# Output projection as three products of high and low parts, and gate logits with the tokens stationary, in a one-core adaLN and mixture-of-experts kernel

### Which function is being tuned?

```python
h = _layernorm(x) * (1 + ca) + sa
qkv = h @ Wqkv_w.T + Wqkv_b                      # q, k, v: 32 heads of 8
ctx = (q @ k.T) @ v                              # no softmax
gh = (g - mean) * rsqrt(var + EPS) * gn_w + gn_b # group norm of ctx over a head and all tokens
x = x + ga * (gh @ out_w.T + out_b)              # the output projection
h = _layernorm(x) * (1 + cb) + sb
logits = h @ gate_w.T                            # the gate logits, 8 per token
routing_weights, selected = phi_routing(logits)  # two best experts and their weights
x = x + gb * sum_e(w_e * (silu(h @ w1[e].T) * (h @ w3[e].T)) @ w2[e].T)
```

### Which lines change?

The output projection takes `gT` and `owg` apart into high parts (`gTh`, `owgh`, rounded by ScalarE) and low parts (`gTl` on VectorE, `owgl` on GpSimd) and sums three products into banks 0 and 1 instead of 2 and 3. On GpSimd `owg` and `owgl` stand before the group norm. On ScalarE the passes over the context stand before the first norm of batch i+2. The gate logits take `h2T` as the stationary operand and come out with tokens on partitions.

```diff
 @@ TensorE
                 if nxt:
                     pe.wait_ge(xn_r, i + 2)
+                    wait(pe, x1_r, i * 2)
...
                 if old:
-                    for k in range(KH):
-                        hold(pe, h2T_r, (i - 2) * 2 + k + 1)
-                        mm = pe.matmul(ps[6][0:E, :], gate[:, k, :], h2T[:, k, :], start=(k == 0), stop=(k == KH - 1))
-                    mm.then_inc(lT_ps, 1)
+                    hold(pe, h2T_r, (i - 1) * 2)
+                    for j in range(NJ):
+                        for k in range(KH):
+                            mm = pe.matmul(ps[6][:, 256 + j * E:256 + (j + 1) * E], h2T[:, k, j * P:(j + 1) * P],
+                                           gate[:, k, :], start=(k == 0), stop=(k == KH - 1))
+                    mm.then_inc(l_ps, 1)
...
-                if old:
-                    hold(pe, lT_r, i - 1)
-                    for j in range(NJ):
-                        mm = pe.transpose(ps[6][:, 256 + j * E:256 + (j + 1) * E], lgT[:, j * P:(j + 1) * P],
-                                          C[0:E, CW["ident"][0]:CW["ident"][0] + E])
-                    mm.then_inc(l_ps, 1)
...
-                def project(n):
-                    for j in (2 * n, 2 * n + 1):
-                        o = ps[2 + n][:, j % 2 * D:(j % 2 + 1) * D]
-                        pe.matmul(o, both[:, :], gao[:, bass.ds(i, 1), :], start=True, stop=False)
+                def high_sums(j):
+                    o = ps[j // 2][:, j % 2 * D:(j % 2 + 1) * D]
+                    pe.matmul(o, both[:, :], gao[:, bass.ds(i, 1), :], start=True, stop=False)
+                    for w in (owgh, owgl):
                         for k in range(KH):
-                            mm = pe.matmul(o, gT[:, k, j * P:(j + 1) * P], owg[:, k, :], start=False, stop=(k == KH - 1))
-                    mm.then_inc(o_ps, 1)
+                            pe.matmul(o, gTh[:, k, j * P:(j + 1) * P], w[:, k, :], start=False, stop=False)
+                def low_sums(j):
+                    for k in range(KH):
+                        if j == 0:
+                            pe.wait_ge(gTl_r, i * 2 + k + 1)
+                        mm = pe.matmul(ps[j // 2][:, j % 2 * D:(j % 2 + 1) * D], gTl[:, k, j * P:(j + 1) * P],
+                                       owgh[:, k, :], start=False, stop=(k == KH - 1))
+                    return mm
                 if cur:
-                    pe.wait_ge(gT_r, i * 2 + 2)
-                    pe.wait_ge(owg_r, i + 1)
...
-                    project(0)
-                    project(1)
+                    pe.wait_ge(owl_r, i + 1)
+                    pe.wait_ge(gTh_r, i * 2 + 2)
+                    high_sums(0)
+                    high_sums(2)
+                    low_sums(0)
+                    low_sums(2)
+                    for j in (1, 3):
+                        high_sums(j)
+                        low_sums(j).then_inc(o_ps, 1)
 @@ ScalarE (keep_logits is gone; hT waits for l_ps instead)
+                if cur:
+                    act.wait_ge(owg_r, i + 1)
+                    act.activation(owgh[:, :, :], owg[:, :, :], ACT.Copy).then_inc(owh_r, 1)
                 if old and nxt:
                     exponents(i - 2)
                 if prv:
                     if nxt:
                         wait(act, scat, 16 + (i - 2) * 128)
                         second_norm(i - 1, q)
+                if cur:
+                    act.wait_ge(gn_r, i + 1)
+                    for dst, ready in ((gTh, gTh_r), (gT, gT_r)):
+                        for h in range(KH):
+                            act.activation(dst[:, h, :], ps[2 + h][:, :], ACT.Identity, bias=gns[:, 1, h:h + 1],
+                                           scale=gns[:, 0, h:h + 1]).then_inc(ready, 1)
                 if cur and nx2:
                     first_norm(i + 2)
...
-                if cur:
-                    act.wait_ge(gn_r, i + 1)
-                    for h in range(KH):
-                        act.activation(gT[:, h, :], ps[2 + h][:, :], ACT.Identity, bias=gns[:, 1, h:h + 1],
-                                       scale=gns[:, 0, h:h + 1]).then_inc(gT_r, 1)
 @@ VectorE
                     dve.tensor_tensor(h, h, modb[1 - q][:, 1:2, :].broadcast_to([P, NJ, D]), ALU.mult).then_inc(md_l, 1)
+                if cur:
+                    for h_ in range(KH):
+                        dve.wait_ge(gT_r, i * 2 + h_ + 1)
+                        dve.tensor_tensor(gTl[:, h_, :], gT[:, h_, :], gTh[:, h_, :].bitcast(F32), ALU.subtract).then_inc(gTl_r, 1)
                 if nxt:
                     dve.wait_ge(ktv_ps, i + 2)
 @@ GpSimd
                 if cur:
-                    group_norm(i)
                     hold(pool, mb_ld, i * 16 + 16)
+                    hold(pool, o_ps, i * 2)
                     pool.tensor_tensor(owg[:, :, :], ow, modb[q][:, 0:1, :].broadcast_to([P, KH, D]), ALU.mult)\
                         .then_inc(owg_r, 1)
+                    hold(pool, owh_r, i + 1)
+                    pool.tensor_tensor(owgl[:, :, :], owg[:, :, :], owgh[:, :, :].bitcast(F32), ALU.subtract).then_inc(owl_r, 1)
+                    group_norm(i)
```

More of the change, by code:

```diff
@@ L130, in adaln_moe_kernel @@
         whi = [sb("whi0", [P, NCH * WC], F32R), None]
+        with ExitStack() as late:
+            chunk0 = sb("chunk0", [P, WC], stack=late)
+            gTh = sb("gTh", [P, KH, S], F32R, stack=late)
+            gTl = sb("gTl", [P, KH, S], F32R, stack=late)
+            owgh = sb("owgh", [P, KH, D], F32R, stack=late)
+            owgl = sb("owgl", [P, KH, D], F32R, stack=late)
         wlo = [sb("wlo0", [P, NCH * WC], F32R), None]
@@ L156, in adaln_moe_kernel @@
         owg = sb("owg", [P, KH, D], stack=att)
-        lgT = sb("lgT", [E, S], stack=att)
+        dl = sb("dl", [P, 2, NJ, E], stack=att)
+        fc = sb("fc", [P, 2, NJ, E], stack=att)
+        un = sb("un", [P, 2, NJ, E], stack=att)
+        dc = sb("dc", [P, 2, NJ, E], stack=att)
+        ex = sb("ex", [P, 2, NJ, E], stack=att)
+        eu = sb("eu", [P, 2, NJ, E], stack=att)
+        oh = sb("oh", [P, 2, NJ, E], stack=att)
+        ssel = sb("ssel", [P, 2, NJ, E], stack=att)
         A1 = sb("A1", [P, sum(ATTP.values())], stack=att)
@@ L192, in adaln_moe_kernel @@
         ixf = sb("ixf", [P, 2, NJ], stack=att)
[L193 to L199, removed]
         sm = sb("sm", [P, 2 * NJ], stack=att)
@@ L206, in adaln_moe_kernel @@
         slf = sb("slf", [P, NJ, E], stack=att)
-        ssel = sb("ssel", [P, 2, NJ, E], stack=att)
         srow = sb("srow", [P, 2 * NJ], stack=att)
@@ L242, in adaln_moe_kernel @@
             sem(n) for n in ("t1_ps", "hT_r", "q_ps", "qT_r", "kv_ps", "kv_r", "ktv_ps", "bd_r"))
-        c_ps, cs_l, cs_r, g_ps, g_cp, gn_l, gn_r, gT_r, owg_r = (
-            sem(n) for n in ("c_ps", "cs_l", "cs_r", "g_ps", "g_cp", "gn_l", "gn_r", "gT_r", "owg_r"))
+        c_ps, cs_l, cs_r, g_ps, g_cp, gn_l, gn_r, gTh_r, gT_r, gTl_r, owg_r, owh_r, owl_r = (
+            sem(n) for n in ("c_ps", "cs_l", "cs_r", "g_ps", "g_cp", "gn_l", "gn_r", "gTh_r", "gT_r", "gTl_r", "owg_r", "owh_r", "owl_r"))
         gv_l, gv_r = sem("gv_l"), sem("gv_r")
@@ L247, in adaln_moe_kernel @@
         ln2_l, bn2, xn2_r, md_l, h2_r = (sem(n) for n in ("ln2_l", "bn2", "xn2_r", "md_l", "h2_r"))
-        t2_ps, h2T_r, lT_ps, lT_r, l_ps, ro_l, dc_r, ex_r, mk_r, r_ps, rp_l, sl_r, scat = (
-            sem(n) for n in ("t2_ps", "h2T_r", "lT_ps", "lT_r", "l_ps", "ro_l", "dc_r", "ex_r", "mk_r", "r_ps", "rp_l", "sl_r", "scat"))
+        t2_ps, h2T_r, l_ps, ro_l, dc_r, ex_r, mk_r, r_ps, rp_l, sl_r, scat = (
+            sem(n) for n in ("t2_ps", "h2T_r", "l_ps", "ro_l", "dc_r", "ex_r", "mk_r", "r_ps", "rp_l", "sl_r", "scat"))
         short_r = sem("short_r")
@@ L449, in step @@
                 if old:
-                    for k in range(KH):
-                        hold(pe, h2T_r, (i - 2) * 2 + k + 1)
-                        mm = pe.matmul(ps[6][0:E, :], gate[:, k, :], h2T[:, k, :], start=(k == 0), stop=(k == KH - 1))
-                    mm.then_inc(lT_ps, 1)
+                    hold(pe, h2T_r, (i - 1) * 2)
[4 more added lines that the diff above has]
+                    mm.then_inc(l_ps, 1)
                 if cur:
                     pe.wait_ge(qT_r, i * 2 + 2)
-                    wait(pe, x1_r, i * 2)
                     for h in range(KH):
                         pe.matmul(ps[2 + h][:, :], bd[:, h, :], qT[:, h, :], start=True, stop=True).then_inc(c_ps, 1)
-                if old:
-                    hold(pe, lT_r, i - 1)
-                    for j in range(NJ):
-                        mm = pe.transpose(ps[6][:, 256 + j * E:256 + (j + 1) * E], lgT[:, j * P:(j + 1) * P],
-                                          C[0:E, CW["ident"][0]:CW["ident"][0] + E])
-                    mm.then_inc(l_ps, 1)
                 if isinstance(i, int) and i == -1:
@@ L697, in step @@
                 last = not nxt
[L698 to L703, removed]
                 if nxt:
```

(4 more changed lines are left out.)

### What did one profiled run look like?

One profiled execution on the slowest core, in us unless ns is written; L12 is line 12 of the kernel. 1 busy time (PEld: TensorE's weight loads), 2 busy tenths in 40 slices (PEclk: granted clock), 3 DMA queues, 4 the chain that ended last, 5 costly groups with the idle time before them and its releaser, 6 DMA issues.

```text
span 857.3 us, 17924 instructions
## 1 busy us (share of the span) xinstructions
PE 794.2 (93%) x5880; PEld 725.2 (85%) x5881; DVE 486.1 (57%) x1350; ACT 368.1 (43%) x790; POOL 330.3 (39%) x357
## 2 busy tenths in 40 slices
PE   5999999986379999999999999999999999999993
PEld 4766666653279999998999999899999999999993
DVE  4667777766854456445544744464474465444442
ACT  3444444524344355334434533353363354433441
POOL 1222655555632343226224432532344332443441
PEclk9999999996589999999999999999999999999998
DMA  8501222232664236224532722362263312232231
GB/s 357 188 2 44 94 94 94 92 115 88 208 210 86 50 65 180 41 60 97 143 62 38 189 53 46 78 176 44 59 183 49 62 35 49 38 52 50 38 52 20
DMA packets 42915, 78.87 MB, mean 92 GB/s; under 512 B 6770, under 2 KB 26810, under 8 KB 42626
## 3 DMA queue, kind: packets, MB, share of 16 engines
q0 software_dynamic: 17664, 26.66, 16.6%
q1 hardware_dynamic: 18308, 32.97, 11.9%
q10 hardware_dynamic: 6912, 18.88, 7.3%
HBM read 54.96 MB, written 24.31 MB: 92 GB/s over the span
## 4 chain that ended last, share of the span: by engine, by line
PE 81%; DVE 6%; issue 4%; ACT 3%; POOL 2%; DMA 1%; DVEq 0%; SPq 0%; ACTq 0%; POOLq 0%
PE ps L575 42%; PE ps L588 21%; PE ps L533 4%; PE ps L516 3%; PE ps L613 2%; POOL xg L1193 2%; PE ps L558 2%; PE ps L531 1%; PE ps L482 1%; ACT xn L663 1%; DVE st L841 1%; PE ps L629 1%; DVE stc L902 1%; DMA rows<-xg 1%; PE ps L458 1%
## 5 line engine op out<-in xcount | busy, mean ns | idle before, releaser
L575 PE MATMUL ps<-xhi,whi 128*128 128x256 f32 x1024 | 210.1, 287 | 7.7 <-issue 7.7
L575 PE MATMUL ps<-xlo,whi 128*128 128x256 f32 x1024 | 205.5, 282 | 0.0
L575 PE MATMUL ps<-xhi,wlo 128*128 128x256 f32 x1024 | 204.8, 281 | 0.0
L785 ACT ACTIVATE sg<-ps 128x256 f32<-128x256 f32 x256 | 98.2, 384 | 231.3 <-PE ps L575 221.8
L1103 DVE TENSOR_TENSOR hf<-ps,sg 128x256 f32<-128x256 f32 x256 | 108.3, 423 | 145.8 <-ACT sg L785 138.3
L575 PEld LDWEIGHTS ps<-xhi,whi 128*128 128x128 f32 x1024 | 157.6, 190 | 9.5 <-issue 9.2
L1095 DVE TENSOR_TENSOR hlo<-hf,hhi 128x256 fp32r<-128x256 f32 x256 | 108.7, 425 | 100.2 <-ACT hhi L772 100.2
L575 PEld LDWEIGHTS ps<-xlo,whi 128*128 128x128 f32 x1024 | 157.8, 189 | 0.0
L575 PEld LDWEIGHTS ps<-xhi,wlo 128*128 128x128 f32 x1024 | 157.5, 189 | 0.0
L772 ACT ACTIVATE hhi<-hf 128x256 fp32r<-128x256 f32 x256 | 106.8, 417 | 89.8 <-DVE hf L1103 88.9
L588 PE MATMUL ps<-whi,hlo 128*128 128x256 f32 x512 | 144.4, 282 | 0.0
(11 more groups left out here) (184 smaller groups left out, 925.2 us busy)
## 6 DMA issues: line engine op xcount, KB each, us to landing
raw<-we ACTq DMA_DIRECT2D x48, 384.0 KB, 4.0
rows<-xg SPq DMA_DIRECT2D x36, 256.0 KB, 2.8
raw<-we SPq DMA_DIRECT2D x16, 384.0 KB, 5.6
out<-X SPq DMA_DIRECT2D x8, 512.0 KB, 4.5
modb<-modscr SPq DMA_DIRECT2D x8, 384.0 KB, 4.0
X<-x SPq DMA_DIRECT2D x1, 2560.0 KB, 17.6
xg<-padt SPq DMA_DIRECT2D x8, 266.0 KB, 3.1
X<-x SPq DMA_DIRECT2D x3, 512.0 KB, 11.0
```

The lines of the kernel that those rows point to most:

```text
L575: mm = pe.matmul(ps[f % 4][:, o:o + BLK], a[:, at:at + P], b_[:, k, :], start=(k == 0 and a is hi and b_ is xhi), stop=(k == KH - 1 and b_ ...
L785: act.activation(sg[:, f % 2, :], ps[f % 4][:, 0:BLK], ACT.Silu).then_inc(sg_r, 1)
```

### What were the times without the change?

| what | us |
| --- | --- |
| time, median of three runs | 859.44 (858.9 to 861.57) |
| profiled execution, its time | 858.96 |
| profiled execution, its span | 857.3 |
| attention stage to the last residual | 0 to 208.3 |
| end of routing and scatters | 208.3 to 254.6 |
| experts | 254.6 to 857.3 |
| TensorE busy in one step, 115.6 to 139.1 | 22.58 of 23.50 |
| VectorE, ScalarE, GpSimd busy in the same step | 18.16, 11.35, 12.95 |
| mean granted TensorE clock, 185.0 to 208.3 | 0.71 |

### What was predicted before the run?

The prediction took TensorE to set the pace in batches 0 and 1 and a loop through GpSimd in later steps; -3 + 11 + 2, about +10 us, gave 869 us, range 861 to 877.

### Did it help?

Slower: a run takes 2.5% more time than it did.

The changed kernel takes 882.18 us (878.85 to 882.46, four runs) beside 859.88 us (858.9 to 861.57, four runs) of the kernel before. It is slower by 2.5%: the ratio is 1.0251, 95% interval 1.0227 to 1.0276.

What follows compares the result with a forecast made beforehand.

Steps and rivals of the forecast that it cites:

- the loop through GpSimd: Attention stage, later steps: scatters, roots, `owg` to `owgl`, group norm, passes, subtraction and routing close a round of 26.2 us against 23.3.
- The first batches: Output projection in batches 0 and 1, where TensorE sets the pace: products cheaper by 1.4 us a step, about -3 us.
- The four rounds: Attention stage, from one batch's scatters to the next: four steps of 26.2 us against 23.3, costing about 11 us.
- The last step: Subtraction waits behind batch 6's modulation, which eats the 2.9 us the product saves at low clock, and about 2 us more.
- The gate logits set no end: Gate logits lose a ScalarE copy and the transposes, neither of which sets the end; no term in the sum.
- The other side: Rival: GpSimd keeps enough slack, TensorE's saving shows in all eight steps, 11 us, kernel 848 us; chance of faster 0.12.

### Why the prediction named the direction and missed the size

The main cause of the measured outcome is that the change puts `owg`, its rounding on ScalarE and `owgl` ahead of the group norm in GpSimd's program. "The last residual" below is the second half of batch 7's residual addition on VectorE, with which the attention stage ends. With the three operations made for batch 0 only, and everything else of the change in place, it starts at 206.69 us in place of 229.01, as early as before (207.58). With all three kept and the group norm put back in front of them, it starts at 215.47, and the kernel takes 868.9 us in place of 882.2. GpSimd's time makes most of it: with two powers of the same length in the place of `owg` and `owgl`, the last residual still starts at 224.98 us. The other 4 us are VectorE's, held while GpSimd works on these tiles.

The prediction was 869 us, range 861 to 877, and slower with a chance of 0.82. The direction and the loop through GpSimd were right. The sum was -3 us for a cheaper product in the first batches, +11 for four longer rounds and +2 in the last step. At the residuals these three terms measured +0.6, +15.2 and +5.6, together 21.4 us. Each was set about 4 us too low, and the time lies above the range.

- **The first batches: TensorE sets the pace there, and the cheaper product gives about -3 us.** This failed twice. The product is cheaper, but by 0.16 us for a tile of 128 tokens (1.37 to 1.21 us at full clock), 0.6 us a step and not 1.4. The experts' products of 0.117 us each were taken for its price, and here six products took 0.90 us: from start to start the first pair, behind the product that adds the bias, took 0.34 us and the last pair 0.32, only the middle one 0.24. And even that doesn't show: after three batches the residual is 0.6 us late, not 3 early. In batch 0 the projection starts at 43.62 in place of 42.79. VectorE was held beside `owg` and `owgl` in these steps too: in batch 0's step a copy of 0.17 us took 0.80 and a product of averages of 0.16 us took 0.97, and in batch 1's an addition of 0.16 us took 1.08. The residual also has to leave banks 0 and 1 before the next batch's transposes, which then waited 0.88 us. So TensorE no longer set the pace.
- **The four rounds: 26.2 us each in place of 23.3, about 11 us.** A round goes from the scatters of one batch through GpSimd's roots, weights and group norm, ScalarE's passes, VectorE's subtraction and the routing to the next scatters. Right in its parts for the steps of batches 3 and 5, and a little short. The rounds took 26.8, 27.4, 26.8 and 26.0 us, before 22.8, 23.1, 23.4 and 22.8: 14.8 us for the four, and 15.2 us in the residuals of batches 3 to 6. The group norm took 2.8 us (109.72 to 112.52) where 1.9 was foreseen, as one of its operations took 1.14 us in place of 0.19 while VectorE's modulation ran.
- **The step not seen.** The forecast had one loop. In the steps of batches 4 and 6 another one runs: from the late residual through VectorE to the routing. From a residual to the next scatters it took 25.0 us (122.54 to 147.50) where before it took 21.2 (115.56 to 136.79): 2.1 us are two VectorE operations held by GpSimd, 1.2 us the subtraction that now stands in that line. Moving the subtraction behind the routing showed the same from the other side: the kernel then took 887.7 us, because the projection waited for the routing instead.
- **The last step: +2 us, because the subtraction waits behind batch 6's modulation.** The mechanism holds, but the term left the group norm out. The step took 5.6 us more. The timeline of the last step of the changed kernel:

```profile
215.61 1.45 ACT L740 ACTIVATE gTh<-ps,gns 128x512 fp32r<-128x512 f32 x2 [3.44 <-POOL gns L1202]
...
216.95 1.45 ACT L740 ACTIVATE gT<-ps,gns 128x512 f32<-128x512 f32 x2
217.21 0.55 PE L531 MATMUL ps<-gao,both 2*128 2x256 f32 x1 [1.09 <-ACT gTh L740]
...
221.30 1.24 DVE L1043 TENSOR_TENSOR h<-h,modb 128x1024 f32<-128x1024 f32 x1
222.46 1.28 DVE L1047 TENSOR_TENSOR gTl<-gT,gTh 128x512 fp32r<-128x512 f32 x2
...
223.19 1.61 PE L540 MATMUL ps<-owgh,gTl 128*128 128x256 f32 x4 [2.63 <-DVE gTl L1047]
```

The start of the projection in the kernel before:

```profile
197.56 0.58 PE L531 MATMUL ps<-gao,both 2*128 2x256 f32 x1
```

From the start of the projection to the last residual it is 11.8 us (217.21 to 229.01), before 10.0 (197.56 to 207.58). `gT` is there at 218.40, its subtraction starts 4.1 us later behind the modulation, and TensorE waits 2.63 us for it and runs at the half clock. There the product saves 0.43 us a tile (2.52 to 2.09 us for the third), not the 0.7 that the forecast's 2.9 us for four tiles suppose. With the three operations of GpSimd left out this stretch takes 11.8 us too (194.88 to 206.69): these 1.8 us are the 2 that were forecast. The other 3.8 us lie ahead of it. The projection starts 17.0 us after batch 6's residual, before 13.2, and 13.8 with the three operations left out: in this step too the group norm stands behind `owgl`, and ScalarE waits 3.44 us for it. The forecast counted GpSimd's 3.4 us in the four rounds and not here.
- **The gate logits set no end.** Nearly: alone they make the kernel 2.7 us faster (ratio 0.997, 0.9952 to 0.9988), so they are no part of the loss.
- **The other side: GpSimd has slack, the product's saving shows in all eight steps, and the kernel takes 848 us.** With the three operations left out, GpSimd does keep up. The residual of batch 6 then starts 3.3 us ahead of the kernel before (181.05 and 184.35), some 0.5 us a step; as `owg` is missing there too, not all of this need be the product's. The last step takes 2.4 us back, and 0.9 us are left at the last residual, not 11.

The granted clock plays along but doesn't lead. In the changed kernel the projection of batch 3 ran at the lower level (1.2 of 2.4 GHz) behind a wait of 4.59 us. With that wait and the one in batch 5 filled with useless products, the projection of batch 3 took 4.9 us in place of 8.2, and the kernel gained only 1.8 us.

With the group norm in front, 7.9 us at the last residual remain, 3.5 of them in batch 3's step and 4.7 in the last. In these two steps TensorE waits for `owgl` (2.24 and 1.42 us), and in the last also 2.45 us for the subtraction. No run takes these waits away one by one.

### What carries over to other kernels?

Before work is added to an engine that is 55% busy, follow the loop that passes through it from step to step: GpSimd's 3.4 us ahead of the group norm cost more in a step than TensorE saved, and with the same instructions behind the group norm the last residual came 13.5 us earlier. Put preparations behind what others wait for, into a wait of the engine: with the group norm in front GpSimd still waited 5.2 us for the routing. Making these weights a whole step ahead was not tried. Where two loops share an engine, moving one operation out of the way of one can lengthen the other, so both have to be summed.

### What did the runs show of the hardware?

GpSimd's work on large tiles held VectorE to its end. A VectorE operation on 128x32 values took 1.30 us beside `owg` (1.30 us) and 0.18 us without it; the other way round, a GpSimd operation on 128x2 values took 1.14 us in place of 0.19 while VectorE's modulation ran. VectorE's additions that read PSUM and one tile in SBUF were not held: three of them took 1.88 us beside `owg` in the kernel before (from 128.26), and 1.88 us with no large tile on GpSimd in the changed kernel (from 137.42).

The Trainium skill, page "SBUF — State Buffer", section "Who interferes with whom", says that a VectorE instruction with two SBUF inputs contends with a GpSimd instruction that reads SBUF, and that the one that issues first blocks the other. For `owg` and `owgl` the trace agrees: 1.30 us and 1.13 us in place of 0.18 and 0.16, each behind a GpSimd operation that had started before. The same page, section "SBUF: two separate sides", says that the lock lasts for the whole instruction. Here a run differs: beside a GpSimd power of 128x6 values that took 1.32 us and reads SBUF too, the same VectorE operation took 0.19 us. The measurement decides: this long GpSimd operation on few values didn't hold VectorE.
